# Gated cross-attention block: keys and values projected ahead of the tokens

## The chip, the cores and the metric

The program runs on the eight cores of one Trainium2 chip. Each core takes one of the eight sequences and its own copy of all weights; the cores do not talk to each other. The time is in device microseconds (us), taken on the slowest core, so what counts is not the mean core but the one that ends last. A core has five engines with one instruction queue each: PE (matmul), DVE (vector), ACT (scalar), POOL (GpSimd) and SP, which here only issues DMAs. They meet through semaphores.

## The reference

For one core, with 512 tokens `x`, 512 context rows `ctx`, a width of 512 and 16 heads of 64:

```
q, k, v = layernorm(x) @ Wq.T + bq,  ctx @ Wk.T + bk,  ctx @ Wv.T + bv
x = x + tanh(g0) * (softmax(q k.T / 8) v) @ Wo.T
h = bit_linear(layernorm(x), w1)            # inputs to 8 bits, weights to -1, 0, 1
h = silu(depthwise_conv1d(h))               # three taps along the tokens
x = x + tanh(g1) * bit_linear(h, w2)
```

Softmax, normalisation and products are in float32. The kernel gets near that by writing each operand as a high part in the engine's reduced format (`fp32r`) and a low part, the rest, and by adding three products: high by high, low by high, high by low.

## The kernel before, in words

The work is written out by hand, engine by engine; no scheduler moves anything. The attention is done in 8 pairs of heads. The prologue, the stretch before the first score, is what the change touches. It makes seven *tasks* (`FIRST_TASKS`, L43): four turns of normalised tokens (`X`, 128 tokens each, a transposition on PE, L895), then the first pair's keys (`K`, L927), its queries (`Q`, L927) and the first two blocks of values (`V`, L902). Keys and values need only the context and their weights; queries need the turned tokens.

All loads stand in SP's queue in one order (L353 to L366): token halves `x_sb` of 512 KB, a context half `ct_raw` of 512 KB, weight blocks of 256 KB into `stage`, a table of constants, the other context half, then more weight blocks, then pieces of the later layers' weights into `prep`.

What each engine does in the prologue:

- PE first multiplies a tile of ones 24 times (`WAKE`, L933), whose result nobody reads. Then it runs the tasks in order.
- DVE takes the tokens' statistics in two pairs (L699), the mean and variance (L703, L706), normalises four tiles (L712), and makes the low part of each task (L685 for `X`, L695 for `K` and `Q`, L690 for `V`).
- ACT writes high parts: of the context (L517, one instruction per 128 rows), of weight blocks (L491) and of each task (L498, L505, L501).
- POOL takes the reciprocal root (`rstd`, L408), then low parts of the context (L403) and of weight blocks (L399).

The first score (L953) waits for the low part of `Q` and stands on PE behind `V`. Seven tasks share four banks of PE's accumulator: the third task after a bank's last one may not start until that one's high and low parts are out. `task_low` and `weight_low` are counters: a wait for the third value of `task_low` means the third task of the order.

Of the kernel before, what the change touches and what calls it, by code (L numbers as in the profile page):

```python
# [16 lines left out]
ALU = mybir.AluOpType  # L17
# [25 lines left out]
FIRST_TASKS = [("X", 0), ("X", 1), ("X", 2), ("X", 3), ("K", 0), ("Q", 0), ("V", 0)]  # L43
# [7 lines left out]
BLOCKS = [("K", 0), ("Q", 0), ("V", 0, 0), ("V", 0, 1), ("K", 1), ("Q", 1), ("V", 1, 0), ("V", 1, 1)]  # L51
# [5 lines left out]
NFIRST_BLOCKS = 5  # L57
STAGES = 6
WAKE = 24
# [93 lines left out]
def wait(eng, sem, value):  # L153

    if value > 0:
        eng.wait_ge(sem, value)
# [21 lines left out]
def gated_cross_attention_block(nc, x, ctx_t, wq, wk, wv, wo, w1, w2, consts_dram, ident16_in, out):  # L178
    with ExitStack() as stack:
# [3 lines left out]
        def sem(name):  # L183
            return stack.enter_context(nc.semaphore(name))
# [65 lines left out]
        ct_high, ct_low = sem("ct_high"), sem("ct_low")  # L250
# [53 lines left out]
        def previous_on_bank(n):  # L304

            return n - 4 if n <= NFIRST else n - 1
# [30 lines left out]
        def _(sp):  # L337
            def load_block(i):

                wait(sp, weight_low, i + 1 - STAGES)  # L340
                sp.dma_start(stage[:, i % STAGES], block_dram(i)).then_inc(stage_in[i % STAGES], 16)

# [10 lines left out]
            sp.dma_start(x_sb[:, 0:2], half_x[:, 0:2]).then_inc(x_in[0], 16)  # L353
            sp.dma_start(x_sb[:, 2:4], half_x[:, 2:4]).then_inc(x_in[1], 16)
            sp.dma_start(ct_raw[:, 0:2], half_ct[:, 0:2]).then_inc(ct_in[0], 16)
            load_block(0)
            sp.dma_start(consts[:], consts_dram).then_inc(consts_in, 16)
            sp.dma_start(ct_raw[:, 2:4], half_ct[:, 2:4]).then_inc(ct_in[1], 16)
            load_block(1)
            load_block(2)  # L360
            load_block(3)
# [28 lines left out]
        def _(pool):  # L390
# [4 lines left out]
            def split_low(i):  # L395

                pool.wait_ge(weight_high, i + 1)
                high, low = block_parts(i)
                pool.tensor_tensor(low, stage[:, i % STAGES], high.bitcast(F32), ALU.subtract).then_inc(weight_low, 1)  # L399

            def context_tokens_low(c):
                pool.wait_ge(ct_high, c + 1)
                pool.tensor_tensor(ctL[:, c], ct_raw[:, c], ctH[:, c].bitcast(F32), ALU.subtract).then_inc(ct_low, 1)  # L403


            pool.wait_ge(half_set, 2)
            pool.wait_ge(var_done, 1)
            pool.tensor_tensor(rstd[:], var_eps[:], minus_half[:], ALU.pow).then_inc(rstd_done, 1)  # L408
            for c in range(1, DC):
                context_tokens_low(c)  # L410
            split_low(0)
            for i in SPLITS[-1][1:]:
                split_low(i)
# [72 lines left out]
        def _(act):  # L486
# [25 lines left out]

            for c in range(DC):
                if c == 2:
                    split_high(0)
                act.wait_ge(ct_in[c // 2], 16)
                act.copy(ctH[:, c], ct_raw[:, c]).then_inc(ct_high, 1)  # L517
            act.wait_ge(consts_in, 16)
            act.mul(bq8[:], bq_sb, float(DK) ** -0.5).then_inc(bias_scaled, 1)
            for t in range(TC):  # L520
                high_part("X", t)
                if t == 0:
                    split_high(1)
            act.activation(tanh_gates[:], gates, ACT.Tanh).then_inc(gates_done, 1)
            split_high(2)
            split_high(3)
            high_part("K", 0)
# [3 lines left out]
            high_part("V", 0)  # L531
# [125 lines left out]
        def _(dve):  # L657
# [38 lines left out]

            for t in range(TC):
                dve.wait_ge(x_in[t // 2], 16)
                ins = dve.bn_stats(stats[:, t], x_sb[:, t])  # L699
# [8 lines left out]
            dve.wait_ge(ct_high, 1)  # L708
            dve.tensor_tensor(ctL[:, 0], ct_raw[:, 0], ctH[:, 0].bitcast(F32), ALU.subtract).then_inc(ct_low, 1)
            dve.wait_ge(rstd_done, 1)  # L710
            for t in range(TC):
                dve.tensor_scalar(xn_in[:, t], x_sb[:, t], mean_var[:, t, 0:1], rstd[:, t:t + 1], ALU.subtract, ALU.mult).then_inc(xn_done, 1)  # L712
            for t in range(TC):
                low_part("X", t)
            low_part("K", 0)
            low_part("Q", 0)
            low_part("V", 0)
# [159 lines left out]
        def _(pe):  # L877
# [35 lines left out]
            def project_first(kind):  # L913

                n = nth(kind, 0)
                acc = task_bank(n)
                pe.wait_ge(task_low, previous_on_bank(n))
                (aH, aL), (bH, bL) = weights[kind], (xnH, xnL) if kind == "Q" else (ctH, ctL)
                for i, (a, b) in enumerate(((aH, bH), (aH, bL), (aL, bH))):
                    if i != 1:  # L920
                        pe.wait_ge((weight_high, None, weight_low)[i], nth_block(kind, 0))
                    for c in range(DC):
                        if i < 2 and kind == "K":
                            pe.wait_ge((ct_high, ct_low)[i], DC if i else c + 1)
# [213 lines left out]
```

## Time and profile before

| what | value |
|---|---|
| median of three runs | 298.86 us (296.63 to 309.58) |
| profiled execution, its own time | 298.48 us |
| span of its slowest core (core 1) | 296.7 us |
| spans of the eight cores | 290.6 to 296.7 us |
| PE busy / ACT / DVE / POOL on core 1 | 250.1 / 206.9 / 192.5 / 162.5 us |

The span goes from a core's first to its last instruction; 1.8 us of the profiled execution's time lie around it. Matmul records overlap each other, so PE's busy time says little on how well it is used; the granted clock (1.00 is 2.4 GHz, 0.50 is 1.2 GHz) says more. Every core has its own trace, and the views can be taken for each.

### The profile page before, as it was taken

How to read it: one execution, taken by the hardware profiler on the slowest of the kernel's cores; microseconds unless marked ns; L12 is line 12 of the kernel's file. 1: busy time of each engine (PE TensorE's matmuls, PEld its weight loads, DVE VectorE, ACT ScalarE, POOL GpSimd, SP SyncE). 2: the span in 40 equal slices, each digit the busy share in tenths (PEclk: the TensorE clock that was granted, in tenths of full speed). 3: DMA queues.
4: the chain of work that ended last, by engine and by line, in shares of the span. 5: the costliest groups of instructions: out<-in, count | busy, mean ns of one | idle time of the engine just before them, and what ended most of it. 6: DMA issues, size and time to landing. Idle time of an engine off the chain costs nothing.

```text
span 296.7 us, 4179 instructions; the slowest of 8 cores (290.6 to 296.7 us)
## 1 busy us (share of the span) xinstructions
PE 250.1 (84%) x1348; PEld 189.9 (64%) x1348; DVE 192.5 (65%) x325; ACT 206.9 (70%) x442; POOL 162.5 (55%) x189
## 2 busy tenths in 40 slices
PE   8289875999999999999999959968991967845895
PEld 8168564888879878788788638756881433424342
DVE  1582525177676766687667754642688399999854
ACT  1352559389999868999999999862087687961370
POOL 0483134533663725958558479751397299780460
PEclk9859998699999999999999966979998797985599
DMA  6982131702343302354526334000580000000003
GB/s 157 305 259 80 35 107 35 221 32 71 112 162 93 133 0 73 106 160 160 179 73 209 106 110 154 27 0 2 219 348 1 0 2 0 0 0 0 2 0 141
DMA packets 14069, 28.73 MB, mean 97 GB/s; under 512 B 1632, under 2 KB 1760, under 8 KB 13536
## 3 DMA queue, kind: packets, MB, share of 16 engines
q1 hardware_dynamic: 14048, 28.47, 29.6%
q8 instruction: 11, 0.18, 0.3%
q14 instruction: 10, 0.08, 0.1%
HBM read 27.41 MB, written 1.05 MB: 96 GB/s over the span
## 4 chain that ended last, share of the span: by engine, by line
PE 65%; DVE 16%; ACT 8%; issue 5%; POOL 3%; DMA 3%; SPq 0%; DVEq 0%; ACTq 0%; POOLq 0%
PE banks L909 12%; PE banks L902 9%; PE banks L953 8%; PE banks L962 8%; PE banks L981 7%; PE banks L1082 6%; PE banks L973 5%; PE banks L974 5%; DVE conv L836 3%; DVE chunk_max L845 3%; DMA x_sb<-in_x 3%; PE banks L927 2%; DVE hidden L829 2%; DVE probs L712 2%; ACT probs L539 2%
## 5 line engine op out<-in xcount | busy, mean ns | idle before, releaser
L419 POOL TENSOR_SCALAR probs<-probs,inv_sum 128x512 f32<-128x512 f32 x64 | 43.6, 693 | 60.5 <-DVE inv_sum L727 60.4
L539 ACT ACTIVATE probs<-banks,neg_max 128x512 f32<-128x512 f32 x64 | 43.7, 695 | 7.2 <-DVE neg_max L722 7.0
L722 DVE TENSOR_REDUCE neg_max<-banks 128x2 f32<-128x1024 f32 x32 | 38.9, 1216 | 10.9 <-PE banks L953 10.9
L962 PE MATMUL banks<-consts,probs 128*128 128x128 f32 x256 | 36.2, 287 | 10.3 <-DVE ptL L732 9.3
L732 DVE TENSOR_TENSOR ptL<-banks,ptH 128x512 fp32r<-128x512 f32 x64 | 41.1, 682 | 5.2 <-ACT ptH L547 5.0
L962 PEld LDWEIGHTS banks<-consts,probs 128*128 128x128 f32 x256 | 31.2, 147 | 15.3 <-POOL probs L419 9.3
L547 ACT CAST ptH<-banks 128x512 fp32r<-128x512 f32 x64 | 34.5, 594 | 5.0 <-PE banks L962 4.8
L973 PE MATMUL banks<-ptH,vHL 128*128 128x512 f32 x64 | 27.6, 431 | 0.8 <-DVE context L740 0.8
L974 PE MATMUL banks<-ptL,vHL 128*128 128x512 f32 x64 | 26.5, 415 | 0.0
L902 PE MATMUL banks<-wVH,acts 128*128 128x256 f32 x128 | 25.8, 301 | 0.6 <-POOL wVL L399 0.3
L1071 PE MATMUL banks<-xqT,w1q 128*128 128x512 bf16 x64 | 18.4, 425 | 7.3 <-DVE hidden L829 7.1
L740 DVE SCALAR_TENSOR_TENSOR context<-banks,consts,low_rows 64x512 f32<-64x512 f32 x16 | 11.9, 744 | 16.3 <-ACT low_rows L552 16.1
L902 PEld LDWEIGHTS banks<-wVH,acts 128*128 128x128 f32 x128 | 21.4, 204 | 1.7 <-issue 1.1
L477 POOL TENSOR_TENSOR conv<-conv,left_tap 128x512 f32<-128x512 f32 x14 | 20.2, 1451 | 3.5 <-ACT conv L635 2.8
L981 PE MATMUL banks<-acts,cH 128*128 128x512 f32 x64 | 20.9, 396 | 0.0
L909 PE MATMUL banks<-acts,wQH 128*128 128x512 f32 x56 | 19.5, 409 | 1.5 <-ACT vHL L501 1.5
L511 ACT ACTIVATE prep<-prep 128x512 f32<-128x512 f32 x32 | 20.4, 640 | 0.0
L909 PE MATMUL banks<-acts,wKH 128*128 128x512 f32 x56 | 19.5, 410 | 0.0
L690 DVE TENSOR_TENSOR vHL<-banks,vHL 128x256 fp32r<-128x256 f32 x16 | 6.0, 420 | 20.2 <-ACT vHL L501 20.2
L836 DVE SCALAR_TENSOR_TENSOR conv<-hidden,consts,conv 128x512 f32<-128x512 f32 x18 | 18.5, 1039 | 0.7 <-POOL conv L477 0.7
L902 PE MATMUL banks<-wVL,acts 128*128 128x256 f32 x64 | 18.9, 295 | 0.0
L1082 PE MATMUL banks<-w2q,act_q 128*128 128x512 bf16 x64 | 16.6, 428 | 1.4 <-DVE act_q L870 1.4
(126 smaller groups left out, 590.4 us busy)
## 6 DMA issues: line engine op xcount, KB each, us to landing
prep<-in_w SPq DMA_DIRECT2D x48, 256.0 KB, 3.2
act_out<-in_w SPq DMA_DIRECT2D x4, 1024.0 KB, 9.7
stage<-in_wk SPq DMA_DIRECT2D x8, 256.0 KB, 2.7
stage<-in_wq SPq DMA_DIRECT2D x8, 256.0 KB, 3.6
stage<-in_wv SPq DMA_DIRECT2D x8, 256.0 KB, 3.3
stage<-in_wo SPq DMA_DIRECT2D x8, 256.0 KB, 3.4
x_sb<-in_x SPq DMA_DIRECT2D x2, 512.0 KB, 6.6
ct_raw<-in_ctx_t SPq DMA_DIRECT2D x2, 512.0 KB, 9.5
```

Of the source, the lines that this page charges most:

```text
L419: pool.tensor_scalar(tile, tile, inv_sum[:, u % 2, q:q + 1], 1.0, ALU.mult, ALU.mult).then_inc(probs_done, 1)
L539: act.activation(probs[:, u % 2, q], scores[:, u % 2, q], ACT.Exp, bias=neg_max[:, u % 2, q:q + 1], accum_out=row_sum[:, u % 2, q:q + 1]). ...
L547: act.copy(pt_tile(ptH, u, q), turned[:, q]).then_inc(pt_high, 1)
L722: dve.tensor_reduce(neg_max[:, u % 2], scores[:, u % 2], AX_X, ALU.max, negate=True).then_inc(max_done, 1)
L732: dve.tensor_tensor(pt_tile(ptL, u, q), turned[:, q], pt_tile(ptH, u, q).bitcast(F32), ALU.subtract).then_inc(pt_low, 1)
L902: mm = pe.matmul(acc[:, i * 4 * DK:(i + 1) * 4 * DK], a[:, c, t * P:(t + 1) * P], b[:, c], start=(n == 0), stop=(n == 3 * DC - 1))
L909: mm = pe.matmul(acc, a[:, c], b[:, c], start=(n == 0), stop=(n == 3 * DC - 1))
L962: mm = pe.transpose(turned[:, q, c], probs[:, u % 2, q, c * P:(c + 1) * P], ident)
L973: pe.matmul(head_out, v, ptH[:, c, h % 2], start=(c == 0), stop=False)
L974: mm = pe.matmul(head_out, v, ptL[:, c, h % 2], start=False, stop=(c == TC - 1))
L981: mm = pe.matmul(token_acc[t], a[:, c, t * P:(t + 1) * P], b[:, c], start=(c == 0 and a is cH and b is woH), stop=(c == NP - 1 and b is woL))
L1082: return pe.matmul(token_acc[t], act_q[:, f, t * P:(t + 1) * P], w2q[:, f], start=(f == 0), stop=(f == FC - 1))
```

## The change

The loads change their order: key weights, both context halves, both value blocks, constants, then tokens, then query weights. The tasks change theirs: `K`, `V`, four `X`, `Q`. The other engines' queues follow. The low parts of the context are made by DVE for three of the four row blocks and by POOL for one; before, POOL made three and DVE one. POOL gets a new wait for all four normalised tiles ahead of the low part of the query weights. PE's opening run of multiplications of ones grows from 24 to 30.

```diff
-FIRST_TASKS = [("X", 0), ("X", 1), ("X", 2), ("X", 3), ("K", 0), ("Q", 0), ("V", 0)]
+FIRST_TASKS = [("K", 0), ("V", 0), ("X", 0), ("X", 1), ("X", 2), ("X", 3), ("Q", 0)]
-BLOCKS = [("K", 0), ("Q", 0), ("V", 0, 0), ("V", 0, 1), ("K", 1), ...
+BLOCKS = [("K", 0), ("V", 0, 0), ("V", 0, 1), ("Q", 0), ("K", 1), ...
+CONTEXT_LOW_ON_DVE, CONTEXT_LOW_ON_POOL = (0, 1, 2), (3,)
-WAKE = 24
+WAKE = 30
...
-            sp.dma_start(x_sb[:, 0:2], half_x[:, 0:2]).then_inc(x_in[0], 16)
-            sp.dma_start(x_sb[:, 2:4], half_x[:, 2:4]).then_inc(x_in[1], 16)
+            load_block(0)
             sp.dma_start(ct_raw[:, 0:2], half_ct[:, 0:2]).then_inc(ct_in[0], 16)
-            load_block(0)
-            sp.dma_start(consts[:], consts_dram).then_inc(consts_in, 16)
             sp.dma_start(ct_raw[:, 2:4], half_ct[:, 2:4]).then_inc(ct_in[1], 16)
             load_block(1)
             load_block(2)
+            sp.dma_start(consts[:], consts_dram).then_inc(consts_in, 16)
+            sp.dma_start(x_sb[:, 0:2], half_x[:, 0:2]).then_inc(x_in[0], 16)
+            sp.dma_start(x_sb[:, 2:4], half_x[:, 2:4]).then_inc(x_in[1], 16)
             load_block(3)
...
+            split_low(0)
+            for c in CONTEXT_LOW_ON_POOL:
+                context_tokens_low(c)
+            split_low(1)
+            split_low(2)
             pool.wait_ge(half_set, 2)
             pool.wait_ge(var_done, 1)
             pool.tensor_tensor(rstd[:], var_eps[:], minus_half[:], ALU.pow).then_inc(rstd_done, 1)
-            for c in range(1, DC):
-                context_tokens_low(c)
-            split_low(0)
-            for i in SPLITS[-1][1:]:
+
+            pool.wait_ge(xn_done, TC)
+            for i in SPLITS[-1][3:]:
                 split_low(i)
...
+            split_high(0)
             for c in range(DC):
-                if c == 2:
-                    split_high(0)
                 act.wait_ge(ct_in[c // 2], 16)
                 act.copy(ctH[:, c], ct_raw[:, c]).then_inc(ct_high, 1)
+            split_high(1)
+            split_high(2)
             act.wait_ge(consts_in, 16)
             act.mul(bq8[:], bq_sb, float(DK) ** -0.5).then_inc(bias_scaled, 1)
+            high_part("K", 0)
+            split_high(3)
+            high_part("V", 0)
             for t in range(TC):
                 high_part("X", t)
...
+            for c in CONTEXT_LOW_ON_DVE:
+                dve.wait_ge(ct_high, c + 1)
+                dve.tensor_tensor(ctL[:, c], ct_raw[:, c], ctH[:, c].bitcast(F32), ALU.subtract).then_inc(ct_low_dve, 1)
             for t in range(TC):
+                if t == 2:
+                    low_part("K", 0)
                 dve.wait_ge(x_in[t // 2], 16)
                 ins = dve.bn_stats(stats[:, t], x_sb[:, t])
...
+            low_part("V", 0)
             for t in range(TC):
                 low_part("X", t)
-            low_part("K", 0)
             low_part("Q", 0)
-            low_part("V", 0)
...
+            project_first("K")
+            project("V", 0)
             pe.wait_ge(consts_in, 16)
             for t in range(TC):
                 project("X", t)
-            project_first("K")
             project_first("Q")
-            project("V", 0)
```

PE, from its first instruction to the first score, before (`ones`: the opening run; `consts,probs`: a turn of tokens; `wK`, `wQ`, `wV`: the products of keys, queries and values, of which the rows with `wV` go on in the same two shapes; `kH,qH`: the first score):

```order
L933 MATMUL banks<-ones 128x128 x24
L895 MATMUL banks<-consts,probs 128x128 x16
L927 MATMUL banks<-acts,wKH 128x512 x8
L927 MATMUL banks<-acts,wKL 128x512 x4
L927 MATMUL banks<-acts,wQH 128x512 x8
L927 MATMUL banks<-acts,wQL 128x512 x4
L902 MATMUL banks<-wVH,acts 128x256 x2
L902 MATMUL banks<-wVL,acts 128x256
...
L953 MATMUL banks<-kH,qH 128x512 x2
```

and of the change:

```order
L943 MATMUL banks<-ones 128x128 x30
L937 MATMUL banks<-acts,wKH 128x512 x8
L937 MATMUL banks<-acts,wKL 128x512 x4
L907 MATMUL banks<-wVH,acts 128x256 x2
L907 MATMUL banks<-wVL,acts 128x256
...
L900 MATMUL banks<-consts,probs 128x128 x16
L937 MATMUL banks<-acts,wQH 128x512 x8
L937 MATMUL banks<-acts,wQL 128x512 x4
L963 MATMUL banks<-kH,qH 128x512 x2
```

Twelve products of keys and 24 of values now stand ahead of the turned tokens, and nothing stands between the last product of queries and the first score.

DVE in the same stretch, before (`stats`, `mean_var`, `var_eps`: statistics of the tokens; `acts<-ct_raw`: a low part of the context; `probs<-x_sb`: normalised tokens; `acts<-banks`: low part of turned tokens):

```order
L699 BN_STATS stats<-x_sb 128x6 x4
L703 BN_AGGR mean_var<-stats 128x2 x4
L706 TENSOR_SCALAR var_eps<-mean_var 128x4
L709 TENSOR_TENSOR acts<-ct_raw,acts 128x512
L712 TENSOR_SCALAR probs<-x_sb,mean_var,rstd 128x512 x4
L685 TENSOR_TENSOR acts<-banks,acts 128x4x128 x4
L695 SCALAR_TENSOR_TENSOR kL<-banks,consts,kH 128x512
L695 SCALAR_TENSOR_TENSOR qL<-banks,bq,qH 128x512
L690 TENSOR_TENSOR vHL<-banks,vHL 128x4x64 x2
```

and of the change:

```order
L702 TENSOR_TENSOR acts<-ct_raw,acts 128x512 x3
L707 BN_STATS stats<-x_sb 128x6 x2
L698 SCALAR_TENSOR_TENSOR kL<-banks,consts,kH 128x512
L707 BN_STATS stats<-x_sb 128x6 x2
L711 BN_AGGR mean_var<-stats 128x2 x4
L714 TENSOR_SCALAR var_eps<-mean_var 128x4
L718 TENSOR_SCALAR probs<-x_sb,mean_var,rstd 128x512 x4
L693 TENSOR_TENSOR vHL<-banks,vHL 128x4x64 x2
L688 TENSOR_TENSOR acts<-banks,acts 128x4x128 x4
L698 SCALAR_TENSOR_TENSOR qL<-banks,bq,qH 128x512
```

The low part of the keys now splits the statistics in two, and that of the values stands between the normalised tokens and the low parts of the turned ones.

## Rows read from the trace of the kernel before

**Rows 1.** Cores: span from first to last instruction and mean granted clock.

```profile
core 1: 296.7 us, clock 0.901
...
core 3: 294.1 us, clock 0.906
...
core 7: 292.4 us, clock 0.917
```

**Rows 2.** Chain of waits of core 1, first 30 us: start, us, what.

```profile
1.22 8.13 DMA x_sb<-in_x
...
20.00 6.88 PE banks L927 x24
26.88 2.87 PE banks L902 x24
```

**Rows 3.** Stretches of core 1: length, PE, PEld, DVE, ACT, POOL busy; clock, DMA share, GB/s.

```profile
9.00:12.40 3.40, 0.00 (x0) 0.00 (x0) 2.53 (x8) 1.66 (x3) 0.89 (x1) 1.00 0.99 281
...
14.60:19.60 5.00, 4.03 (x16) 2.85 (x17) 5.00 (x5) 2.68 (x6) 5.00 (x4) 0.50 0.96 286
```

**Rows 4.** The same view of core 7.

```profile
9.00:11.70 2.70, 0.00 (x0) 0.00 (x0) 2.14 (x6) 1.55 (x3) 2.20 (x2) 1.00 0.94 263
...
12.20:15.10 2.90, 2.90 (x14) 2.90 (x15) 2.90 (x5) 2.81 (x7) 2.19 (x2) 0.50 0.96 324
15.20:18.20 3.00, 3.00 (x15) 2.47 (x15) 1.73 (x3) 2.12 (x5) 3.00 (x4) 1.00 1.01 297
```

**Rows 5.** Core 7, DMA of the first value block: issue in us, time to landing.

```profile
L341 SPq DMA_DIRECT2D stage<-in_wv x1: 761/761/761, 5.0 to 5.0; - x1
...
DMA to landing us min/median/max: 9.1/9.1/9.1
```

**Rows 6.** The same DMA on core 1.

```profile
L341 SPq DMA_DIRECT2D stage<-in_wv x1: 432/432/432, 5.2 to 5.2; - x1
...
DMA to landing us min/median/max: 10.2/10.2/10.2
```

**Rows 7.** Order of time, core 7: start, us, engine, line [idle before <-releaser].

```profile
1.05 7.46 PE L933 MATMUL banks<-ones 128*128 128x128 f32 x48 [1.05 <-POOL ones L393]
...
7.36 1.29 DVE L699 BATCH_NORM_STATS2 stats<-x_sb 128x6 f32<-128x512 f32 x2 [1.93 <-DMA x_sb<-in_x]
...
8.89 1.14 ACT L517 CAST acts<-ct_raw 128x512 fp32r<-128x512 f32 x2 [6.89 <-DMA ct_raw<-in_ctx_t]
...
10.57 3.89 DVE L712 TENSOR_SCALAR probs<-x_sb,mean_var,rstd 128x512 f32<-128x512 f32 x4 [0.33 <-POOL rstd L408]
...
12.21 1.14 ACT L517 CAST acts<-ct_raw 128x512 fp32r<-128x512 f32 x2 [1.65 <-DMA ct_raw<-in_ctx_t]
12.91 2.69 POOL L403 TENSOR_TENSOR acts<-ct_raw,acts 128x512 fp32r<-128x512 f32 x2 [1.15 <-ACT acts L517]
...
14.38 2.55 DVE L685 TENSOR_TENSOR acts<-banks,acts 128x512 fp32r<-128x512 f32 x4
...
18.07 2.54 POOL L399 TENSOR_TENSOR wVL<-stage,wVH 128x512 fp32r<-128x512 f32 x2
18.21 2.04 PE L927 MATMUL banks<-acts,wQH 128*128 128x512 f32 x8
...
20.09 1.09 PE L927 MATMUL banks<-acts,wQL 128*128 128x512 f32 x4
...
22.01 0.75 DVE L695 SCALAR_TENSOR_TENSOR qL<-banks,bq,qH 128x512 fp32r<-128x512 f32 x1 [2.12 <-ACT qH L505]
...
23.98 0.50 PE L953 MATMUL banks<-kH,qH 64*128 64x512 f32 x2
...
24.70 0.76 DVE L690 TENSOR_TENSOR vHL<-banks,vHL 128x256 fp32r<-128x256 f32 x2 [1.95 <-ACT vHL L501]
```

**Rows 8.** Normalised tiles on core 7: ns min/median/max, first and last start.

```profile
L712 DVE TENSOR_SCALAR probs<-x_sb,mean_var,rstd x4: 535/1008/1584, 10.6 to 12.9; 128x512 f32<-128x512 f32 x4
```

**Rows 9.** Order of time, core 1: the first eight products of keys.

```profile
19.65 3.49 PE L927 MATMUL banks<-acts,wKH 128*128 128x512 f32 x8
```

More of the change, by code:

```diff
@@ L47 @@
 NFIRST, NTASKS = len(FIRST_TASKS), len(ORDER)
-BLOCKS = [("K", 0), ("Q", 0), ("V", 0, 0), ("V", 0, 1), ("K", 1), ("Q", 1), ("V", 1, 0), ("V", 1, 1)]
+BLOCKS = [("K", 0), ("V", 0, 0), ("V", 0, 1), ("Q", 0), ("K", 1), ("Q", 1), ("V", 1, 0), ("V", 1, 1)]
 for _p in range(2, NP):
@@ L249, in gated_cross_attention_block @@
         x_in, ct_in = [sem(f"x_in{t}") for t in range(2)], [sem(f"ct_in{c}") for c in range(2)]
-        ct_high, ct_low = sem("ct_high"), sem("ct_low")
+        ct_high, ct_low_dve, ct_low_pool = sem("ct_high"), sem("ct_low_dve"), sem("ct_low_pool")
         weight_high, weight_low = sem("weight_high"), sem("weight_low")
@@ L402, in context_tokens_low @@
                 pool.wait_ge(ct_high, c + 1)
-                pool.tensor_tensor(ctL[:, c], ct_raw[:, c], ctH[:, c].bitcast(F32), ALU.subtract).then_inc(ct_low, 1)
+                pool.tensor_tensor(ctL[:, c], ct_raw[:, c], ctH[:, c].bitcast(F32), ALU.subtract).then_inc(ct_low_pool, 1)
+            split_low(0)
[3 more added lines that the diff above has]
+            split_low(2)
             pool.wait_ge(half_set, 2)
@@ L511, in magnitudes @@
                 act.activation(prep[:, g % PREP_STAGES], prep[:, g % PREP_STAGES], ACT.Abs, accum_out=abs_sum[:, ("w1", "w2").index(w), j:j + 1]).then_inc(summed, 1)
+            split_high(0)
             for c in range(DC):
-                if c == 2:
-                    split_high(0)
                 act.wait_ge(ct_in[c // 2], 16)
                 act.copy(ctH[:, c], ct_raw[:, c]).then_inc(ct_high, 1)
+            split_high(1)
+            split_high(2)
             act.wait_ge(consts_in, 16)
             act.mul(bq8[:], bq_sb, float(DK) ** -0.5).then_inc(bias_scaled, 1)
+            high_part("K", 0)
+            split_high(3)
+            high_part("V", 0)
             for t in range(TC):
                 high_part("X", t)
-                if t == 0:
-                    split_high(1)
             act.activation(tanh_gates[:], gates, ACT.Tanh).then_inc(gates_done, 1)
-            split_high(2)
-            split_high(3)
-            high_part("K", 0)
             act.wait_ge(bias_scaled, 1)
@@ L530, in _ @@
             split_high(4)
-            high_part("V", 0)
             def exponentials(u):
@@ L706, in _ @@
             dve.tensor_scalar(var_eps[:], mean_var[:, :, 1], LN_EPS, float(DK), ALU.add, ALU.mult).then_inc(var_done, 1)
-            dve.wait_ge(ct_high, 1)
-            dve.tensor_tensor(ctL[:, 0], ct_raw[:, 0], ctH[:, 0].bitcast(F32), ALU.subtract).then_inc(ct_low, 1)
             dve.wait_ge(rstd_done, 1)
@@ L916, in project_first @@
                 acc = task_bank(n)
-                pe.wait_ge(task_low, previous_on_bank(n))
+                wait(pe, task_low, previous_on_bank(n))
                 (aH, aL), (bH, bL) = weights[kind], (xnH, xnL) if kind == "Q" else (ctH, ctL)
@@ L922, in project_first @@
                     for c in range(DC):
-                        if i < 2 and kind == "K":
-                            pe.wait_ge((ct_high, ct_low)[i], DC if i else c + 1)
+                        if i == 0 and kind == "K":
+                            pe.wait_ge(ct_high, c + 1)
+                        if i == 1 and kind == "K":
+                            if c in CONTEXT_LOW_ON_DVE:
+                                pe.wait_ge(ct_low_dve, CONTEXT_LOW_ON_DVE.index(c) + 1)
+                            else:
+                                pe.wait_ge(ct_low_pool, CONTEXT_LOW_ON_POOL.index(c) + 1)
                         if i < 2 and kind == "Q" and c == 0:
```

## The prediction

> **What bounds the kernel now.** I read the cores' spans first, because the slowest decides. They reach from 290.6 to 296.7 us, and core 1, the last, also has the lowest granted clock [rows 1]. So the question is what makes core 1 late and whether the change takes that away, or whether another core is then last.
>
> The chain of waits of core 1 comes next. It starts with the second half of the tokens, which lands at 9.35 us (1.22 + 8.13), goes through statistics, normalised and turned tokens, and then runs 9.75 us on PE alone: 24 products of keys and queries in 6.88, 24 of values in 2.87 [rows 2]. The first score follows at 29.7. On core 7 it starts at 23.98 [rows 7], although core 7 does the same work.
>
> The stretches of the two cores tell the 5.7 us apart. Both have a hole with no product between the opening run and the first turned tokens [rows 3, 4]; in it PE's clock falls to 0.50. On core 7 it is back at 1.00 by 15.2; on core 1 it is still 0.50 through 14.6 to 19.6, and the first eight products of keys take 3.49 us [rows 9], where eight of queries take 2.04 on core 7 at full clock [rows 4, 7]. Its tokens also landed 2.0 us later (9.35 against 7.36). Behind the first score core 7 needs 268.4 us more (292.4 - 23.98), core 1 only 267.0 (296.7 - 29.7).
>
> What the change must be judged by is therefore the start of the first score on each core, and above all on those that aren't late now.
>
> **The change, part by part.**
>
> *Loads.* In the new order key weights, context, value weights and constants stand ahead of the tokens. Up to the end of the tokens that is 0.25 + 1.0 + 0.5 + 0.11 + 1.0 = 2.86 MB. Before, the same sum (1.0 tokens, 1.0 context, 0.25 key, 0.11 constants, 0.25 query, 0.25 value weights) was in when the first value block landed: 5.0 + 9.1 = 14.1 us on core 7 [rows 5], 5.2 + 10.2 = 15.4 on core 1 [rows 6]. So I take the second token half to land at 14.1 and 15.4 instead of 7.36 and 9.35: 6.7 and 6.0 us later. That is the price of the change. Transfers behind the tokens (query weights, later layers' pieces) move by no more than the reshuffled bytes; query weights are wanted last in the prologue.
>
> *Keys.* The context is complete after 1.25 MB. On core 7, 1.0 MB was in at 7.36 and 1.5 MB at 8.89 [rows 7]; I take 8.1. Two casts by ACT (1.14) give 9.3, one low part by POOL (half of 2.69) 10.6; the three that DVE takes over cost 0.7 or so each (half the price of POOL's) and end before that. Six more products of ones are 12 more of the 48 passes that took 7.46 us: at the mean 1.9 us, so the run ends at 8.5 + 1.9 = 10.4, and it is hidden as far as the context's low part is late anyway. Twelve products take 2.97 us (18.21 to 21.18, the end of the queries in [rows 7]). Keys end between 11.9 (five products after the last low part) and 13.4. High and low part of a task take 1.58 us (21.18 to 22.76 for the queries). The keys' low part leaves DVE between 13.5 and 15.0; it stands ahead of the second pair of statistics. I take 14.4, near the tokens' 14.1.
>
> *Values.* POOL's two low parts (2.54) [rows 7] follow its 10.6, so values start at 13.2 and, at 2.87 [rows 2], end at 16.1. Their weights are in by then: 1.75 MB lies between the 1.5 MB at 8.89 and the 2.36 MB at 12.21 [rows 7].
>
> *Tokens to first score.* On core 7, from 14.4:
> - second pair of statistics to the first normalised tile: 10.57 - 7.36 = 3.2 [rows 7], so 17.6.
> - four normalised tiles: 3.89 before [rows 7], but single ones took 535 ns and others 1584 [rows 8], while POOL was subtracting beside them. The new wait holds POOL still until all four are out: 4 x 0.535 = 2.1. So 19.7. (If POOL were not the reason, 3.9 stands: an end of the range.) Behind that wait POOL has the query weights' low part, out at 19.7 + 1.3 = 21.0 and wanted for the last third of the queries, and the next keys' low part, which ACT delivers later in any case. SP's loads that wait for these counts move with them; their users come in the second pair of heads, so I cost them at nothing.
> - low part of values 0.76, four low parts of turned tokens 2.55 [rows 7]: 23.0. PE's 16 turns and ACT's copies run beside these.
> - the last eight of twelve products of queries need the last low part: 2.0, so 25.0.
> - high and low part of the queries 1.58: 26.6, first score.
>
> Before, values ran between queries and score and hid those 1.58 us; now nothing does. The sum is 12.2 us from tokens to score. Core 7 goes from 23.98 to 26.6: **2.6 us later**, span 295.0. Core 1 goes from 29.7 to 15.4 + 12.2 = 27.6: **2.1 us earlier**, span 294.6. Core 3 stands between in clock; with half of the two shifts it ends at 294.4, with core 7's whole shift at 296.7. So the slowest ends near 295.0 instead of 296.7, and with the 1.8 us around the span (298.5 - 296.7) the time would be 296.8 if the clock holds.
>
> *The clock.* PE is now busy from the opening run to the end of values without the hole of 3.7 us [rows 7]. But a new hole opens: values end at 16.1, the first normalised tile is out at 17.6 + 0.5 = 18.1, so about 2 us, and after the third turn PE waits again for DVE. Core 7 fell to 0.50 after 3.2 us without a product [rows 4]. Whether 2 us with scattered turns behind them make it fall no row shows. If it falls and stays low through the queries, twelve products cost 12/8 x (3.49 - 2.04) = 2.2 us more [rows 7, 9]; if not, nothing. I take half, 1.1, because one of eight cores with a late end is enough to show it. That gives **297.9 us**.
>
> Here a rule of the Trainium skill speaks against the change: "TensorE: Matmul & The Clock Gate", section "Part 4: PE-mode transpose", says that turning tiles does not count as activity of PE the way products do, so that the full clock does not come on for it. By it the low clock would reach from the values' end into the queries on every core, and the sum would be 296.8 + 2.2 = 299.0. The trace does not agree: on core 7, PE did nothing but turn tiles from 12.2 to 15.1, at 0.50, and had 1.00 right after [rows 4]. On core 1 the same turns, with gaps between (4.03 of 5.00 us busy), did not bring the clock back [rows 3].
>
> The profiled execution (298.5) lies 0.1% under the median of the runs shown (298.86); I set nothing off for that.
>
> **The rivals.**
>
> 1. *Forecast: the cores come closer together* (0.47). Core 1 gains, the early ones lose, the clock costs some of them about half a low stretch: 297.9, by itself 296.5 to 299.3.
> 2. *The clock holds everywhere* (0.20): 296.8. For it: the hole is shorter than any that [rows 3, 4] show with a fall. Lower end, with a span spread as between the two quicker runs shown (2.2 us): 294.6.
> 3. *A new hole takes the clock for all of the queries* (0.18): slower than before, 299.0, and with core 3 shifted like core 7 300.7. It decides from the point where the tokens' chain leaves PE as idle as the old hole did. For it: DVE's queue now holds two other tasks' low parts inside the tokens' chain. Against: core 7's recovery while turning [rows 4].
> 4. *The keys come late and hold the tokens* (0.10): DVE can't take the second statistics before the keys' low part. Each us that keys end after 12.8 moves the score by one. With the normalised tiles not quicker either (3.9 instead of 2.1) the sum grows by 1.8 to 298.6 without any loss of clock, and with one 1 us late on top to 299.6.
> 5. *The change does not start the keys early* (0.05), because the context is as late as now (12.21 [rows 7] instead of 8.1): everything in "Keys" moves by 4 and the score on core 7 to 30: 300.
>
> **How the numbers follow.** The time is the forecast's. Its range reaches to the lower end of case 2 and past case 3, 294.6 to 301.0; what is left out is core 3 at the worst of cases 3 and 4 together, or a lucky span, under 2 in 10. A 2% change would be 6.0 us, which is about what this kernel's measurement can tell from none; the shown runs spread by more. No case gets there: faster needs a first score at 21, before the tokens' chain of 12.2 us can end; slower needs two of the bad cases at once. Faster 0.04, within 0.90, slower 0.06.
>
> **What would show it.** Second token half near 14 to 15.5 us on all cores; first scores between 26 and 28 on all cores, where they were 24 to 29.7; keys done before 13.5, values before 18; normalised tiles at 535 ns each; a hole of about 2 us between values and turns, and the clock of the queries at 1.00 or 0.50 by core. If the scores start before 25 on core 7, the tokens landed sooner than the byte count says or the chain was shortened where I didn't see it; if after 28, the keys or the clock held it.

## The result, and the profile after

The changed kernel takes 298.66 us (median of 21 runs, 297.1 to 299.73). The kernel before, run beside it on the same chip, takes 296.71. The ratio is 1.0069 with a 95% interval of 1.0049 to 1.009, so the change makes the kernel slower by 0.7%. One of the three runs of before shown ahead, 309.58, is of a disturbed kind that the ratios and the means of spans below leave out; with it their median read 298.86.

The forecast was 297.9: the time lies 0.76 us above it, inside the range. But 297.9 was argued as a little less than before, and it is more. The two misses add up: 0.76 on the time after, and 1.77 on the starting point (298.48 of the profiled execution against 296.71).

The profiled execution of after took 297.1 us, the lowest of its 21 runs. Its page begins:

```profile
span 295.3 us, 4205 instructions; the slowest of 8 cores (291.6 to 295.3 us)
```

Its cores are (span, mean granted clock):

```profile
core 1: 294.4 us, clock 0.918
...
core 3: 291.6 us, clock 0.934
...
core 5: 295.3 us, clock 0.918
...
core 7: 293.1 us, clock 0.929
```

Against [rows 1], core 1 is 2.3 us shorter, core 3 2.5, core 7 0.7 longer. By this pair of traces the change is a gain, and that is the trap of this case.

The chain of waits of core 5, now the last (start, us, what):

```profile
3.60 9.52 DMA x_sb<-in_x
...
14.43 0.65 DVE kL L698
15.08 1.20 DVE stats L707 x2
...
22.26 3.10 PE banks L937 x12
...
26.18 0.76 DVE qL L698
```

It still starts with the tokens, but here with their first half, which lands at 13.12 (3.60 + 9.52); in [rows 2] the second half was in at 9.35. Keys' low part stands between two pieces of statistics, and of the 9.75 us of products on PE only the twelve of queries (3.10) are left.

On core 7 the second token half (L361) is issued and lands as follows (ns of the issue, its start, us to landing):

```profile
L361 SPq DMA_DIRECT2D x_sb<-in_x x1: 1603/1603/1603, 4.1 to 4.1; - x1
...
DMA to landing us min/median/max: 9.3/9.3/9.3
```

That is 13.4 us; on core 1 it is 13.9. The prologue of core 7 in order of time (start, us, engine, line, in brackets the idle time before and its releaser):

```profile
11.91 1.10 PE L937 MATMUL banks<-acts,wKL 128*128 128x512 f32 x4
...
13.77 0.75 DVE L698 SCALAR_TENSOR_TENSOR kL<-banks,consts,kH 128x512 fp32r<-128x512 f32 x1 [0.59 <-ACT kH L510]
...
14.44 1.28 DVE L707 BATCH_NORM_STATS2 stats<-x_sb 128x6 f32<-128x512 f32 x2
...
17.63 1.92 DVE L718 TENSOR_SCALAR probs<-x_sb,mean_var,rstd 128x512 f32<-128x512 f32 x4 [1.22 <-POOL rstd L414]
...
20.12 2.47 DVE L688 TENSOR_TENSOR acts<-banks,acts 128x512 fp32r<-128x512 f32 x4
...
21.70 2.15 PE L937 MATMUL banks<-acts,wQH 128*128 128x512 f32 x8 [0.77 <-ACT acts L503]
...
26.42 0.50 PE L963 MATMUL banks<-kH,qH 64*128 64x512 f32 x2 [1.63 <-DVE qL L698]
```

Beside [rows 7], the first score moves from 23.98 to 26.42. And the stretches of core 7 that answer to [rows 4] (length, PE, PEld, DVE, ACT, POOL busy; clock, DMA share, GB/s): keys, values, the new hole, the turns:

```profile
10.00:13.00 3.00, 3.00 (x14) 2.11 (x13) 1.11 (x2) 0.98 (x3) 3.00 (x3) 1.00 0.96 312
...
16.60:18.30 1.70, 0.00 (x0) 0.01 (x1) 0.67 (x2) 0.54 (x1) 0.99 (x1) 1.00 0.98 310
18.30:21.00 2.70, 2.17 (x16) 1.69 (x16) 2.70 (x7) 1.59 (x4) 1.27 (x1) 1.00 0.89 310
```

The old hole is gone. A new one stands behind the values, 1.7 us here and 1.1 to 2.6 over the eight cores, and in this execution the clock stays at 1.00 over it on all eight.

### The profile page after: what moved, and what is told of

The parts are those of the page before. It is cut to its first block, busy times and chain, and to the rows that moved or that the text cites. A ratio compares the mean times of both kernels' runs of the same rounds, so it can differ in the third digit from the quotient of the medians.

```text
span 295.3 us, 4205 instructions; the slowest of 8 cores (291.6 to 295.3 us)
## 1 busy us (share of the span) xinstructions
PE 248.3 (84%) x1360; PEld 187.4 (63%) x1360; DVE 189.3 (64%) x327; ACT 207.1 (70%) x442; POOL 159.3 (54%) x187
## 4 chain that ended last, share of the span: by engine, by line
PE 57%; DVE 15%; ACT 9%; DMA 8%; issue 5%; POOL 4%; SPq 1%; ACTq 0%; DVEq 0%; POOLq 0%
PE banks L914 12%; PE banks L963 8%; PE banks L972 8%; PE banks L907 8%; PE banks L1092 6%; PE banks L983 5%; PE banks L984 5%; DMA act_out<-in_w 4%; DVE conv L841 3%; DMA x_sb<-in_x 3%; DVE chunk_max L850 3%; DVE hidden L834 2%; ACT probs L542 2%; PE banks L1081 1%; DVE neg_max L727 1%
## 5 line engine op out<-in xcount | busy, mean ns | idle before, releaser
L972 PE MATMUL banks<-consts,probs 128*128 128x128 f32 x256 | 35.6, 281 | 10.7 <-DVE ptL L737 9.7
L972 PEld LDWEIGHTS banks<-consts,probs 128*128 128x128 f32 x256 | 30.1, 144 | 16.5 <-POOL probs L424 9.7
L907 PE MATMUL banks<-wVH,acts 128*128 128x256 f32 x128 | 26.2, 304 | 2.2 <-POOL wVL L400 1.9
L984 PE MATMUL banks<-ptL,vHL 128*128 128x512 f32 x64 | 26.6, 416 | 0.0
L745 DVE SCALAR_TENSOR_TENSOR context<-banks,consts,low_rows 64x512 f32<-64x512 f32 x16 | 11.9, 744 | 16.5 <-ACT low_rows L555 16.2
```

The costliest lines, as they stand in the source:

```text
L907: mm = pe.matmul(acc[:, i * 4 * DK:(i + 1) * 4 * DK], a[:, c, t * P:(t + 1) * P], b[:, c], start=(n == 0), stop=(n == 3 * DC - 1))
L972: mm = pe.transpose(turned[:, q, c], probs[:, u % 2, q, c * P:(c + 1) * P], ident)
L984: mm = pe.matmul(head_out, v, ptL[:, c, h % 2], start=False, stop=(c == TC - 1))
```

## The experiments

Each run below has one trace of eight cores. "First score" is the mean of the eight first starts of that instruction, and in brackets the earliest and latest core; "rest" is the mean of what follows it. Ratios are to the kernel before on the same chip, with a 95% interval.

| run | first score, us | rest, us | slowest span, us | ratio |
|---|---|---|---|---|
| before, profiled ahead | 25.75 (24.0 to 29.7) | 266.9 | 296.7 | 1 |
| e0 before again | 25.03 (24.0 to 26.6) | 265.8 | 292.8 | 1.0003 [0.9969, 1.0037] |
| after, first trace | 26.85 (26.4 to 27.1) | 266.75 | 295.3 | 1.0069 [1.0049, 1.009] |
| e9 after again | 28.50 (27.5 to 30.0) | 267.8 | 297.9 | 1.01 [1.0034, 1.0166] |
| e1 loads alone | 34.63 (33.4 to 35.5) | 266.0 | 302.5 | 1.0291 [1.024, 1.0341] |
| e2 tasks alone | 31.69 (29.6 to 35.9) | 266.6 | 304.0 | 1.0301 [1.0246, 1.0356] |
| e3 keys' low part later | 26.74 (25.9 to 28.8) | 266.5 | 295.1 | 1.006 [1.0026, 1.0095] |
| e4 before, longer opening | 25.50 (23.8 to 28.3) | 266.2 | 295.9 | 1.0022 [0.9998, 1.0046] |
| e5 after, no POOL wait | 28.67 (27.2 to 30.1) | 267.1 | 298.0 | 1.0142 [1.0109, 1.0175] |
| e6 e4 and earlier key weights | 27.98 (26.4 to 29.4) | 266.8 | 297.4 | 1.0075 [1.0042, 1.0109] |
| e7 after, opening of 24 | 26.79 (26.1 to 28.4) | 266.7 | 295.2 | 1.0055 [1.0026, 1.0084] |
| e8 tokens first, mended | 23.94 (22.7 to 26.2) | 267.1 | 292.6 | 0.9944 [0.9915, 0.9972] |
| e10 values last | 30.39 (28.3 to 32.5) | 266.2 | 299.0 | 1.0147 [1.0094, 1.0201] |
| e11 e8, opening of 24 | 24.39 (22.9 to 26.5) | 267.4 | 293.0 | 0.9922 [0.989, 0.9955] |

The rest lies between 265.8 and 267.8 in every trace, and two traces of one kernel differ in it by 1.1. The first score goes from 23.9 to 34.6. So what sets the kernels apart is the first score, but a difference of 1 us in the rest of two traces tells nothing. My theory (A in the expectations) is that the late core 1 of [rows 1] was one execution's draw, and that after's late tokens cost all cores. The rivals were that core 1 is late in every execution, that a hole ahead of the turns takes the clock (C), and that something new in after's queues is the price.

**e0: the kernel before, unchanged, in another execution.**

> The kernel before once more, for the trace of a second execution. Theory A (the starting point was wrong): the changed kernel does what the sum said, first scores at 26.4 to 27.1 us on all cores, and the miss lies in core 1 of the one trace of before, whose first score at 29.7 is no property of the kernel. Then here no core is as late as that: first scores 24 to 27, mean 25.0 to 25.8, slowest span 293.5 to 295.5. Theory B (the change costs something behind the first score): here again some core starts its scores at 29 or later, and what follows the first score is shorter than in the changed kernel by 1.5 to 2 us on the mean core, where A expects the same 266.5 to 267.1.

Three of its cores (span, mean granted clock):

```profile
core 1: 290.6 us, clock 0.928
core 2: 292.8 us, clock 0.917
...
core 6: 292.4 us, clock 0.917
```

The first four products of scores on these cores, of which core 2 is the latest of the eight and core 6 the earliest (ns min/median/max, first and last start):

```profile
L953 PE MATMUL banks<-kH,qH x4: 386/442/498, 24.6 to 25.4; 64*128 64x512 f32 x4
...
L953 PE MATMUL banks<-kH,qH x4: 393/446/501, 26.6 to 27.4; 64*128 64x512 f32 x4
...
L953 PE MATMUL banks<-kH,qH x4: 392/443/493, 24.0 to 24.8; 64*128 64x512 f32 x4
```

Core 1 starts its first score at 24.6, not 29.7, and ends at 290.6, not 296.7. Over the 57 comparable executions of before beside these experiments, the slowest core's span has a mean of 294.3 and a core's span one of 292.0; the profiled 296.7 stands near the top. Over the 20 of after, on the chip of the result, the two means are 296.7 and 294.0. So after loses 2.0 us on the mean core and 2.4 on the slowest. Long executions of before are no rarity beside the result, though: five of its runs there took 298.2 to 299.4 us, twelve 295.1 to 296.9. Which cores made those five long is not on record.

**e9: the kernel after, unchanged, in another execution.**

> The changed kernel once more, for a second trace. Its first trace had the clock at 1.00 on all eight cores up to the scores and first scores at 26.4 to 27.1, at 297.1 us, the lowest of 21 runs (median 298.7). If the median is above it because the clock falls on single cores between values and queries, a core here has 0.50 before 25 us and its first score at 28 to 29.5. If no core has, first scores at 26.3 to 27.3 again and the rest of the program, 265 to 268.5 by core, makes the spread.

Stretches of core 1 in this execution: the hole, the turns, the queries:

```profile
17.10:19.50 2.40, 0.00 (x0) 0.00 (x0) 1.14 (x7) 0.53 (x1) 1.04 (x1) 1.00 1.00 285
19.60:22.60 3.00, 2.86 (x16) 2.09 (x16) 3.00 (x8) 1.66 (x3) 1.27 (x1) 0.68 0.84 318
23.50:27.40 3.90, 3.90 (x9) 3.04 (x10) 0.51 (x1) 0.00 (x0) 0.00 (x0) 0.50 0.19 69
```

Its first products of queries in order of time:

```profile
23.43 3.75 PE L937 MATMUL banks<-acts,wQH 128*128 128x512 f32 x8 [0.77 <-ACT acts L503]
```

The clock falls inside the turns and the first eight products of queries take 3.75 us instead of the 2.15 of core 7 above. It fell on seven of the eight cores (six of them between 18.7 and 20.7 us); in the first trace of after it fell on none. The mean first score is 1.65 us later than there. Of this, 0.5 us stand ahead of the first normalised tile. From that tile to the first score every core took 8.8 us in the first trace; here it is 8.8 on cores 4 and 6, 9.4 to 9.7 on cores 0, 2 and 5, and 11.1 on cores 1, 3 and 7, so the clock's share is 1.2 us on the mean core. This execution (299.76) and the other of this kernel beside it (298.82) both lie above the first trace's 297.1.

**e1: the loads of after in the kernel before, its tasks unchanged.**

```diff
+            load_block(0)                # key weights
+            ...both context halves, load_block(2), load_block(3), constants
             ...both token halves
+            load_block(1)                # query weights
```

> The kernel before with the change's order of loads alone (key weights, context, value weights, constants, tokens, query weights); tasks and engines as before. Chain theory (the tokens' landing sets the start of the scores, and all products stand behind it): tokens land at 13.4 to 15.4 instead of 7.4 to 9.4, first scores at 29 to 31, time 300 to 302, ratio 1.012 to 1.018. Rival (PE's order of tasks, not the landing, sets the start): the landing is hidden, first scores below 27, ratio at most 1.004.

Stretches of core 7: the hole, the turns, the products of keys:

```profile
11.80:20.30 8.50, 0.00 (x0) 0.00 (x0) 5.25 (x12) 0.00 (x0) 2.90 (x3) 0.50 0.90 278
20.40:25.60 5.20, 4.38 (x17) 3.18 (x18) 5.20 (x6) 2.28 (x4) 5.20 (x4) 0.50 0.02 6
25.70:28.60 2.90, 2.90 (x8) 2.22 (x8) 1.25 (x2) 1.69 (x4) 1.65 (x2) 0.50 0.51 181
```

Its normalised tiles (ns min/median/max, first and last start):

```profile
L712 DVE TENSOR_SCALAR probs<-x_sb,mean_var,rstd x4: 1477/1486/1490, 18.8 to 23.0; 128x512 f32<-128x512 f32 x4
```

Late tokens cost 9.6 us at the first score against e0, where some 5 were expected. PE has nothing to do for 8.5 us and works at 0.50 until 28.7, and all four tiles cost 1.48, with POOL's subtractions beside them, on this core and the seven others. The direction was right, the size 4 us short.

**e2: the tasks of after with the loads of before.**

```diff
+            ...both token halves, first context half
             load_block(0)
+            ...constants, other context half
+            load_block(3)                # query weights
             load_block(1); load_block(2) # value weights
```

> The changed kernel with the old order of loads: tokens first, value weights last, all else as changed. Chain theory with POOL's queue in it: the tokens land at 7 to 9, but the reciprocal root stands on POOL behind the low parts of the value weights, which land at 15 to 16, so normalised tokens start at 18.5 to 19.5 and the first score at 27.5 to 29, time 298 to 300, ratio 1.004 to 1.012. Rival (only the landing counts): first scores at 20 to 23, ratio 0.985 to 0.993.

Core 7 in order of time:

```profile
13.63 1.27 DVE L707 BATCH_NORM_STATS2 stats<-x_sb 128x6 f32<-128x512 f32 x2
...
17.09 0.75 DVE L698 SCALAR_TENSOR_TENSOR kL<-banks,consts,kH 128x512 fp32r<-128x512 f32 x1 [2.19 <-ACT kH L510]
17.76 1.27 DVE L707 BATCH_NORM_STATS2 stats<-x_sb 128x6 f32<-128x512 f32 x2
...
19.88 1.04 POOL L414 TENSOR_TENSOR rstd<-var_eps,minus_half 128x4 f32<-128x4 f32 x1 [2.00 <-DVE var_eps L714]
```

The tokens were in by 7 to 9 us, yet the second pair of statistics runs at 17.76: it stands on DVE behind keys' low part, and the keys end only between 16 and 20 on the cores. The expected direction came, but not for the reason expected (POOL's queue): POOL stood idle for 2.00 us ahead of the reciprocal root, waiting for DVE. It is the prediction's rival 4. Each half of the change alone costs 3%.

**e3: after, with keys' low part behind all statistics.**

```diff
             for t in range(TC):
-                if t == 2:
-                    low_part("K", 0)
                 dve.wait_ge(x_in[t // 2], 16)
...
+            low_part("K", 0)
             dve.wait_ge(rstd_done, 1)
```

> The changed kernel with the low part of the keys on DVE after the statistics (in the pause while POOL takes the reciprocal root) instead of between the two pairs. If the keys' low part holds the tokens' chain, as the trace of the changed kernel reads (second pair of statistics 0.1 to 1.1 us after the landing, mean 0.55), first scores come 0.3 to 0.6 earlier than the changed kernel's 26.8 mean, ratio 1.003 to 1.006 against before. If the landing alone holds it, no difference: 1.006 to 1.008.

On seven cores the first score moves to 25.9 to 27.2; on core 0 it is 28.8: there value weights and tokens came some 3 us later than on core 1, and the clock fell. The ratio's interval covers both theories: inconclusive on the time.

**e5: after without POOL's wait for the normalised tiles.**

```diff
-            pool.wait_ge(xn_done, TC)
```

> The changed kernel without POOL's wait for the four normalised tiles: the query weights' low part runs right after the reciprocal root. If POOL's subtraction beside it is what makes a normalised tile cost 1.48 instead of 0.54 us, one or two tiles take 1.4 to 1.5 us and first scores come 0.9 to 1.9 later than the changed kernel's 26.8; ratio 1.009 to 1.014 against before. If not, tiles stay at 0.54 and the ratio at 1.005 to 1.009.

The normalised tiles on core 7 in after's first trace:

```profile
L718 DVE TENSOR_SCALAR probs<-x_sb,mean_var,rstd x4: 540/542/546, 17.6 to 19.0; 128x512 f32<-128x512 f32 x4
```

and on core 0 of e5:

```profile
L717 DVE TENSOR_SCALAR probs<-x_sb,mean_var,rstd x4: 535/535/1476, 18.3 to 20.6; 128x512 f32<-128x512 f32 x4
```

One of four tiles costs 1.48 us again, on each of the eight cores, and the first score comes 1.8 us later than in after's first trace. On the three cores whose clock held, the stretch from the first tile to the first score takes 9.7 us instead of 8.8: 0.9 is that tile. The rest is the clock, low for 3.4 us on the mean core; as it fell in e9 too, with the wait in place, it can't be put down to this edit, and the mean first score is no later than in e9. In the ratio the loss is clear against the result (1.0142 to 1.0069, the intervals lie apart) but not against e9's two runs (1.01). So the wait is worth 0.9 us of the tokens' chain.

**e7: after with an opening run of 24.**

```diff
-WAKE = 30
+WAKE = 24
```

> The changed kernel with 24 opening products of ones. If the six more are hidden behind the context's arrival, keys end at most 0.6 us earlier and first scores move by 0.0 to -0.4; the clock holds as with 30; ratio 1.004 to 1.008. If the longer opening run is what keeps the clock at 1.00 in the changed kernel, some cores fall to 0.50 before 20 us and first scores there come 1 to 3 us later, ratio 1.010 or more.

No difference in the time. In the trace the rival came true on two cores: their clock fell to 0.50 at 12.8 and at 14.6 us, and they score at 28.4 and 27.6. The six others score at 26.1 to 26.7, a little ahead of the 26.85 with 30. What six more multiplications gain on the one side they cost on the other, as far as one trace shows.

**e10: after with the values behind the queries.**

```diff
-FIRST_TASKS = [("K", 0), ("V", 0), ("X", 0), ("X", 1), ("X", 2), ("X", 3), ("Q", 0)]
+FIRST_TASKS = [("K", 0), ("X", 0), ("X", 1), ("X", 2), ("X", 3), ("Q", 0), ("V", 0)]
```

> The changed kernel with values behind queries again (keys, tokens, queries, values); loads and all else as changed. Chain theory: tokens and queries as in the changed kernel, queries end at 25.0 to 25.5, values add 2.9 and hide the 1.6 of the queries' parts, first scores at 28.0 to 28.5 with the clock held. The hole from keys to turned tokens grows from 2.3 to 5 us, so the clock falls on most cores and costs up to 2.2 more: 28.0 to 31, ratio 1.010 to 1.018. Rival (values between keys and tokens delay the tokens' chain through DVE's and POOL's queues): first scores at or before the changed kernel's 26.8, ratio at most 1.007.

Core 0, the stretches where values stood in after:

```profile
13.30:16.30 3.00, 0.00 (x0) 0.00 (x0) 2.31 (x4) 0.92 (x2) 0.00 (x0) 1.00 1.03 302
16.50:19.70 3.20, 0.00 (x0) 0.00 (x1) 1.83 (x9) 0.14 (x1) 1.04 (x1) 0.50 1.02 289
```

Without values the hole is 6.5 us long on this core (5.8 to 7.7 on the eight), and the clock falls on all of them. The ratio, 1.0147, lies above that of the result, 1.0069, and those two intervals do not overlap (that of e9 does): by this, placing the values early is right, once the tokens are late.

**e4 and e6: the kernel before with the clock kept up.** e4 only lengthens its opening run; e6 also moves POOL's low part of key weights ahead.

```diff
-WAKE = 24
+WAKE = 36                       # e4 and e6
...
             for c in range(1, DC):
+                if c == 2:
+                    split_low(0)      # e6 alone
                 context_tokens_low(c)
-            split_low(0)              # e6 alone
```

> The kernel before with 36 opening products of ones instead of 24, nothing else. Theory C (what the change gains back for its late tokens is a clock held at 1.00): in the kernel before the clock is at 0.50 from about 12 to 15 to 20 us on every core; 12 more products of ones at 0.22 us end at 11.2 to 12.2, where the turned tokens start, so the clock holds, and first scores come 0.7 to 1.3 us earlier than the 25.0 mean of the second trace of before, 23.7 to 24.3; ratio 0.994 to 0.998. Rival (POOL's low part of the key weights bounds the keys, the clock does not matter): at most 0.3 us, ratio 0.998 to 1.001.

> As the run with 36 products, and POOL makes the key weights' low part after the second of the context's four row blocks, while it waits for the other context half, instead of after all four. If POOL's queue bounds the keys, they end 1.0 to 1.3 us earlier once more and first scores come at 22.6 to 23.4; ratio 0.989 to 0.995. If the clock was all, no more than the run with 36 alone.

Both gains failed to come. In e4 the clock held on six cores, but there the first score still came at 23.8 to 25.4, on the mean 0.4 us ahead of e0. On four of the six the keys' products first wait 0.7 to 1.2 us for DVE's low part of the turned tokens; POOL's low part of the key weights holds them by 0.5 us at most (core 7). In e6 that part comes sooner and POOL has no pause any more. Core 7 of e6 in order of time, DVE and POOL side by side:

```profile
11.54 1.26 POOL L403 TENSOR_TENSOR acts<-ct_raw,acts 128x512 fp32r<-128x512 f32 x1
11.61 5.72 DVE L713 TENSOR_SCALAR probs<-x_sb,mean_var,rstd 128x512 f32<-128x512 f32 x4 [0.22 <-POOL rstd L408]
12.76 1.46 POOL L399 TENSOR_TENSOR wKL<-stage,wKH 128x512 fp32r<-128x512 f32 x1
14.18 2.86 POOL L403 TENSOR_TENSOR acts<-ct_raw,acts 128x512 fp32r<-128x512 f32 x2
```

Its tiles one by one:

```profile
L713 DVE TENSOR_SCALAR probs<-x_sb,mean_var,rstd x4: 1477/1490/1495, 11.6 to 15.8; 128x512 f32<-128x512 f32 x4
```

DVE and POOL take turns: four tiles need 5.72 us, one for each subtraction. The turns on PE become sparse, and the clock fell on all eight cores. Keeping the clock up and giving POOL less idle time were no repair; what has to go is the overlap, which e8 tries.

**e8: the task and load order of before, with POOL's wait and after's division of work.** POOL takes no subtraction until the four tiles are out; DVE takes three low parts of the context, between other work; ACT's casts follow.

```diff
+CONTEXT_LOW_ON_DVE, CONTEXT_LOW_ON_POOL = (0, 1, 2), (3,)
+WAKE = 30
...
             pool.tensor_tensor(rstd[:], ...)
-            for c in range(1, DC):
-                context_tokens_low(c)
+            pool.wait_ge(xn_done, TC)
             split_low(0)
+            context_tokens_low(3)
...
+            context_rows_low(0)       # DVE, ahead of the tiles
             for t in range(TC):
                 dve.tensor_scalar(xn_in[:, t], ...)
+            context_rows_low(1)
             for t in range(TC):
+                if t == 2:
+                    context_rows_low(2)
                 low_part("X", t)
```

> The kernel before (tokens loaded and turned first, keys, queries, values) with what the earlier runs point to: POOL waits for the four normalised tiles, as in the change, then makes the key weights' low part and one of the context's, DVE makes three of the context's, ACT copies two turned tiles before the second context half, and 30 opening products. If POOL's subtraction beside DVE was what stretched the tokens' chain and let the clock fall, tiles cost 0.54 us, the clock holds on nearly all cores, first scores come at 22.7 to 24.0, mean 23.4, ratio 0.993 to 0.997 against before. If not, first scores stay at 25 and the ratio at 0.999 to 1.002.

The tiles on core 6:

```profile
L721 DVE TENSOR_SCALAR probs<-x_sb,mean_var,rstd x4: 535/538/545, 10.2 to 11.5; 128x512 f32<-128x512 f32 x4
```

POOL's first two subtractions there, in order of time:

```profile
12.15 1.67 POOL L400 TENSOR_TENSOR wKL<-stage,wKH 128x512 fp32r<-128x512 f32 x1 [2.03 <-DVE probs L721]
13.78 1.84 POOL L404 TENSOR_TENSOR acts<-ct_raw,acts 128x512 fp32r<-128x512 f32 x1
```

This beats both kernels: 294.62 us, 0.6% under the kernel before and, by the two ratios, 1.2% under after. The first score is at 23.94, half a microsecond later than expected; the clock still fell on two cores, and one of them is the latest (26.2). The run changes the wait, the division of work, ACT's order and the opening run together; none has the wait alone in the old order.

**e11: e8 with an opening run of 24.**

> The same with the old 24 opening products. If these hold the clock through the shorter hole (1.3 us longer than with 30), first scores as with 30. If they do not, the clock is at 0.50 on most cores from 12 to 15 us or longer, and first scores are 0.7 to 1.5 us later than with 30; ratio 0.995 to 1.000.

294.79 us; the ratio is as good as that of e8 within the intervals. The clock was at 0.50 for 3.4 to 6.8 us on six cores, the first score 0.45 later. The extra multiplications change the clock but not the time that can be measured.

## Why the prediction was right or wrong

**What bounds the kernel now: wrong, and this is the step that failed.** The prediction took core 1 of one execution as what the change repairs, and credited it with 2.1 us. e0 shows no such core: its latest scores at 26.6, not 29.7. The prediction itself had seven other cores beside it, and read on core 7 that it would lose 2.6; the cores of e0, at 24.0 to 26.6, are all nearer to core 7 than to core 1. Setting nothing off between the profiled 298.48 and the kernel's usual time was the same error: the usual time is 296.71, and the quickest run shown, 296.63, was nearer to it than the median. Against e0, after's first scores are 1.8 us later in its first trace and 3.5 in the second. The spans of many executions put the loss at 2.0 on the mean core and 2.4 on the slowest; by the two medians of the time it is 1.95.

The prediction also read core 1's lateness as landing and clock alone. Its trace holds a third term (start, us):

```profile
13.00 5.83 DVE L712 TENSOR_SCALAR probs<-x_sb,mean_var,rstd 128x512 f32<-128x512 f32 x4 [0.93 <-POOL rstd L408]
...
14.45 2.69 POOL L403 TENSOR_TENSOR acts<-ct_raw,acts 128x512 fp32r<-128x512 f32 x2 [0.25 <-ACT acts L517]
```

The four normalised tiles took 5.83 us, against 3.89 on core 7 [rows 7]. There POOL paused 1.15 us between its subtractions, here only 0.25, so that all four tiles ran beside them; on each other core of that execution at least one tile ran without, in 0.53. In e6 all four tiles are slow on every core, and all eight score at 26.4 to 29.4. So 1.9 of core 1's 5.7 us are the overlap that e8 takes out of the old order.

**Loads: right in kind.** Landing at 13.4 (core 7) and 13.9 (core 1) against the predicted 14.1 and 15.4. The price, a token delay of 6.0 us on core 7, was named as such; it was only weighed against a late core that the next trace does not show.

**Keys and values: right.** Keys end at 13.0 on core 7 (11.9 to 13.4 predicted), their low part leaves DVE at 14.5 (14.4), values end by 16.6 (16.1). Keys' low part does hold the second statistics by 1.0 us (13.4 to 14.44); e2 shows how much worse rival 4 can get, and e3 could not tell whether this 1.0 is worth anything in the time.

**Tokens to first score: right.** From 14.5 to 26.42 on core 7 are 11.9 us, 12.2 predicted. The four tiles take 1.92 us (2.1), because POOL stands still; e5 shows the cause by undoing it. Core 7 was to score at 26.6 and did at 26.42, core 1 at 27.6 and did at 27.0.

**The rest carried over core by core: wrong, by luck without effect.** Core 7 was given the 268.4 us behind its score that [rows 7] and [rows 1] show; it needed 266.7, and core 5, never looked at, needed 268.3 and was last at 295.3 (295.0 predicted). What stands behind the first score differs by execution and by core, and is not carried from one trace to the next.

**The clock: both of its cases occur.** Half of 2.2 us, 1.1, was set off. The first trace paid nothing; the second paid 2.3 us behind the first tile on three cores, where the clock was low through the first eight products of queries, and 1.2 on the mean. Rival 2 (clock holds, 296.8) is the first trace at 297.1, the lowest of 21 runs. Rival 3 (299.0) came on those three cores of the second, at 299.76. The median, 298.66, lies nearer to rival 3 than to the forecast, and the 0.76 us that were missing are of that size; but no run here counts how often each case occurs, so their cause stays open. The rule of the Trainium skill set against the change ("TensorE: Matmul & The Clock Gate", "Part 4: PE-mode transpose": turns do not count as activity of PE as products do) comes out mixed. The first trace kept 1.00 over 2.7 us of turns behind a hole of 1.7; in e9 the clock fell in the turns on five cores and 0.1 us ahead of them on a sixth. On three of these six, cores 0, 2 and 5, it was back at 1.00 by 22.2, 23.5 and 22.9 us, ahead of the first product of queries (23.12, 23.59 and 23.74), with nothing but turns on PE since it had fallen. So turns alone can be followed by the full clock, as on core 7 of [rows 4], which the rule does not allow; on cores 1, 3 and 7 of e9 it came back only behind products.

**Still open.** What decides whether a core's clock falls in a given execution: core 0 had 2.41 us without a product ahead of its turns in both traces of after, kept 1.00 in the first and fell to 0.50 in the second. Further, whether the 2 us spread of the rest has one cause, what e3's edit is worth, and what POOL's wait alone would give in the old order.

## What to carry to other kernels

A late core in one profiled execution is a draw until a second execution, or the spans of the other runs, show it again: judge a change first by what it does to the typical core, and ask which of the shown times the profiled one resembles. A change of several parts can hold a useful one under a costly one; here the wait that keeps POOL from subtracting while DVE normalises, with low parts divided anew between the two, gained 0.6% in the old order of loads and tasks, while in the new order the whole lost 0.7%. Work moved ahead of an input fills the hole in front of it, but the loads moved past that input make it later: here by 6.0 us on core 7.

## What the hardware showed that was not expected

A normalised tile on DVE takes 0.535 to 0.546 us with POOL still and 1.48 to 1.495 in a stream of POOL's subtractions, at one tile for each subtraction. The cost goes both ways: a subtraction of POOL takes 1.26 us where it starts first, 1.46 further on in that stream, and 1.67 to 1.84 beside DVE's low parts in e8. The Trainium skill, "SBUF — State Buffer", section "SBUF: two separate sides", says that POOL and such DVE instructions as need it share one port pair, which goes to one of them for a whole instruction, so that the other waits rather than runs at half rate. The rows of e6 agree in the order, one tile for each subtraction: the first tile starts at 11.61, 0.07 behind POOL's subtraction, and at 1.477 us it ends 0.29 us after that one has (11.54 + 1.26). In the lengths they agree only in part: a tile that waited for that end and then took its 0.535 would have ended 0.25 us later than it did, and the tiles follow each other every 1.4 us ((15.8 - 11.6) / 3), less than 0.535 + 1.26.

A low clock can outlast the return of work: in e1 the granted clock was 0.50 through 5.2 us of turns and the next 2.9 us of products.

The clock of one kernel differed between two executions on most cores at once: it fell on none of eight ahead of the scores in the first trace of after, on seven in the second.
